# Six weight buffers with every piece scaled on VectorE, the activation cast on ScalarE, and a new order of steps

## The edit

The ring gets six places and the gate and up buffers four each instead of six. All 24 scalings run on VectorE and the 16 casts on ScalarE. The warm-up matmuls become 17, 4, 1, 2 in place of 15, 2, 1, 1. The order of steps is new on the four engines; the work of each job on TensorE is as before. Loads and the head of each engine's table are shown; the cut parts are further orders of the same steps.

```diff
-RING = 5
-GU_RING = 6
+RING = 6
+GU_RING = 4
     "sp": (
-        "xload.0 identload.0 xload.1 xload.2 xload.3 load.204 load.205 load.0 load.1 load.200 load.100 "
-        "load.202 load.203 decload.0 maskload.0 load.2 load.3 load.4 load.5 load.6 load.201 load.101 load.7 "
-        "load.102 load.103 load.8 load.9 load.300 load.10 load.11 load.104 load.12 load.105 load.106 load.13 "
-        "load.14 load.301 load.15 load.107 store.0 store.1 store.2 store.3 "
+        "xload.0 identload.0 xload.1 xload.2 xload.3 load.204 load.205 load.202 load.0 load.1 load.2 load.3 "
+        "decload.0 maskload.0 load.4 load.5 load.200 load.201 load.6 load.100 load.7 load.101 load.300 "
+        "load.203 load.102 load.8 load.9 load.10 load.11 load.301 load.12 load.103 load.13 load.104 load.14 "
+        "load.15 load.105 load.106 load.107 store.0 store.1 store.2 store.3 "
     "pe": (
-        "warm.0 xt.0 warm.1 xt.1 warm.2 xt.2 warm.3 v.0 xt.3 v.1 ffn.0 q.0 k.0 ffn.1 k.1 ffn.2 q.1 ffn.3 k.2 "
-        "ffn.4 v.2 ffn.5 k.3 ffn.6 q.2 ffn.7 q.3 ffn.8 v.3 ffn.9 score.0 kt.0 ffn.10 kt.1 ffn.11 kv.0 new.0 "
+        "warm.0 xt.0 warm.1 xt.1 warm.2 xt.2 warm.3 v.0 xt.3 v.1 ffn.0 v.2 ffn.1 k.0 ffn.2 k.1 q.0 ffn.3 q.1 "
+        "ffn.4 q.2 k.2 q.3 v.3 ffn.5 k.3 ffn.6 kt.0 score.0 kt.1 ffn.7 kv.0 ffn.8 kt.2 ffn.9 new.0 ffn.10 "
...
     "act": (
-        "tables.0 xh.0 x8.0 w_high.204 w_high.205 xh.1 x8.1 scale.0 x8.2 xh.2 vtok.0 w_high.200 xh.3 x8.3 "
-        "scale.100 vtok.1 w_high.202 gate.0 up.0 gelu.0 w_high.203 scale.2 scale.3 gate.1 up.1 gelu.1 scale.4 "
+        "tables.0 xh.0 x8.0 w_high.204 w_high.205 x8.1 xh.1 x8.2 xh.2 w_high.202 vtok.0 xh.3 x8.3 vtok.1 "
+        "gate.0 gelu.0 up.0 vtok.2 gate.1 gelu.1 up.1 cast.0 w_high.200 cast.1 w_high.201 up.2 gate.2 gelu.2 "
...
     "dve": (
-        "bn.0 angles.0 norm.0 bn.1 bn.2 bn.3 norm.1 xl.0 norm.2 w_low.204 norm.3 w_low.205 xl.1 round.0 "
-        "scale.1 xl.2 round.1 w_low.200 xl.3 round.100 w_low.202 decay.0 mul.0 rotk.0 cast.0 round.2 act.0 "
+        "bn.0 angles.0 bn.1 norm.0 bn.2 norm.1 bn.3 norm.2 xl.0 w_low.204 w_low.205 norm.3 xl.1 scale.0 xl.2 "
+        "round.0 w_low.202 xl.3 scale.2 scale.1 round.2 round.1 scale.3 round.3 decay.0 scale.4 mul.0 round.4 "
...
-SCALED_BY_DVE = [n for kind, n in steps("dve") if kind == "scale"]
-SCALED_BY_ACT = [n for kind, n in steps("act") if kind == "scale"]
+SCALED = [n for kind, n in steps("dve") if kind == "scale"]
-WARM = (15, 2, 1, 1, 0)
+WARM = (17, 4, 1, 2, 0)
...
-                if kind == "scale":
-                    slot, count = slot_of(n)
-                    act.wait_ge(piece_in[slot], count)
-                    nc.scalar.activation(piece_of(n), ring[:, slot, :], ACT.Copy, scale=F8).then_inc(act_scaled, 1)
...
+                if kind == "cast":
+                    act.wait_ge(act_bf, n + 1)
+                    if n == 0:
+
+                        act.wait_ge(decayed, 2)
+                    nc.scalar.activation(act8[:, n, :], up[:, n % GU_RING, :], ACT.Copy, scale=F8).then_inc(act_f16, 1)
...
-                    nc.vector.tensor_scalar(piece_of(n), ring[:, slot, :], F8, None, ALU.mult).then_inc(dve_scaled, 1)
+                    nc.vector.tensor_scalar(piece_of(n), ring[:, slot, :], F8, None, ALU.mult).then_inc(piece_scaled, 1)
...
-                if kind == "cast":
-                    dve.wait_ge(act_bf, n + 1)
-                    if n == 0:
-
-                        dve.wait_ge(decayed, 2)
-                    nc.vector.tensor_scalar(act8[:, n, :], up[:, n % GU_RING, :], F8, None, ALU.mult).then_inc(act_f16, 1)
```

More of the change, by code:

```diff
@@ L151, in build @@
         ring = at(128, "ring", [P, RING, PIECE], F32)
[L152 to L155, removed]
+        xin = at(152, "xin", [P, C, DIM], F32)
+        xn = at(160, "xn", [P, C, DIM], F32)
+        gate = at(160, "gate", [P, GU_RING, T], BF16)
+        up = at(164, "up", [P, GU_RING, T], BF16)
         q_rot = at(168, "q_rot", [P, G, 2, T], F32)
@@ L204, in build @@
         wp_hi_ready, low_ready = sem("wp_hi_ready"), sem("low_ready")
-        act_scaled, dve_scaled, piece_ready = sem("act_scaled"), sem("dve_scaled"), sem("piece_ready")
+        piece_scaled, piece_ready = sem("piece_scaled"), sem("piece_ready")
         job_done = [sem(f"job_done{b}") for b in range(BANKS)]
@@ L236, in scaled @@
         def scaled(n):
-            if n in SCALED_BY_DVE:
-                return dve_scaled, SCALED_BY_DVE.index(n) + 1
-            return act_scaled, SCALED_BY_ACT.index(n) + 1
+            return piece_scaled, SCALED.index(n) + 1
         def released(n):
```

## The program it belongs to

```python
xn = layernorm(x)                       # x: (8, 512, 512)
q, k, v = split(xn @ w_qkv.T)           # 16 heads of 32
q, k = lrpe(q, theta), lrpe(k, theta)   # concat[x cos, x sin]
# lightning attention in chunks of 128:
#   scores = (q k^T) * diag_decay;  o = scores v + (q * q_decay) state
#   state  = block_decay * state + (k * k_decay)^T v
s = attention(q, k, v) @ w_proj.T
# feed-forward of the same xn, operands rounded to float8_e4m3:
a = gelu(f8(xn) @ f8(w_gating[0])) * (f8(xn) @ f8(w_gating[1]))   # hidden 2048
g = silu(f8(a) @ f8(w_linear))
out = x + s * g
```

## Where the time went without the edit

| what | before |
|---|---|
| device time, three executions | 140.84, 141.34, 151.68 us; median 141.34 |
| profiled execution: its own time | 140.84 us |
| profiled execution: span of the slowest core (core 5) | 139.1 us |
| spans of the 8 cores | 130.0 to 139.1 us |
| busy on the slowest core: PE, DVE, ACT | 124.9, 86.4, 70.8 us |
| moved by DMA | 19.73 MB, mean 142 GB/s |
| PE waiting for up to 2.4 us at a time on ACT `up`, on ACT `gate` | 2.4, 1.9 us in all |

### Profiler output for the unedited kernel

One profiled execution on the slowest core, in us unless ns is written; L12 is line 12 of the kernel. 1 busy time (PEld: TensorE's weight loads), 2 busy tenths in 40 slices (PEclk: granted clock), 3 DMA queues, 4 the chain that ended last, 5 costly groups with the idle time before them and its releaser, 6 DMA issues.

```text
span 139.1 us, 2955 instructions; the slowest of 8 cores (130.0 to 139.1 us)
## 1 busy us (share of the span) xinstructions
PE 124.9 (90%) x1223; PEld 81.4 (59%) x1223; DVE 86.4 (62%) x188; ACT 70.8 (51%) x108; POOL 4.0 (3%) x14
## 2 busy tenths in 40 slices
PE   6935999999948999969999967989999999999992
PEld 2312776867716576646667433949576548756481
DVE  0899916499912987529827295998966092541423
ACT  4065839969244768359346656983740313103030
POOL 1233000000000000000000000000000000000000
PEclk9998579999997799999999999999999999999999
DMA  4999999981479999970000799600000000011012
GB/s 109 157 319 299 191 319 244 332 293 44 123 117 244 296 359 220 282 311 16 0 0 0 231 285 302 247 5 5 2 5 5 0 0 5 0 75 75 17 63 75
DMA packets 6781, 19.73 MB, mean 142 GB/s; under 512 B 1008, under 2 KB 1520, under 8 KB 6768
## 3 DMA queue, kind: packets, MB, share of 16 engines
q1 hardware_dynamic: 6480, 19.53, 48.7%
q10 hardware_dynamic: 288, 0.00, 0.1%
HBM read 18.49 MB, written 1.05 MB: 140 GB/s over the span
## 4 chain that ended last, share of the span: by engine, by line
PE 43%; DMA 37%; DVE 6%; SPq 4%; ACT 4%; issue 3%; DVEq 0%; ACTq 0%
DMA ring<-in_w_gating 14%; DMA ring<-in_w_linear 9%; PE s_ps L711 8%; DMA kdec<-in_kdec 8%; DMA ring<-in_w_qkv 7%; PE gate_ps L697 5%; PE up_ps L697 5%; PE s_ps L637 4%; PE y_ps L672 4%; PE gate_ps L624 3%; PE up_ps L624 3%; SPq L310 2%; PE y_ps L684 2%; PE s_ps L612 2%; PE s_ps L597 2%
## 5 line engine op out<-in xcount | busy, mean ns | idle before, releaser
L624 PE MATMUL gate_ps<-x,wg 128*128 128x512 fp8e4 x64 | 16.5, 380 | 2.4 <-ACT gate L392 1.9
L624 PE MATMUL up_ps<-x,wg 128*128 128x512 fp8e4 x64 | 16.5, 379 | 2.5 <-ACT up L392 2.4
L366 ACT ACTIVATE wg<-ring 128x1024 f16<-128x1024 f32 x10 | 10.5, 1057 | 11.0 <-DMA ring<-in_w_gating 11.0
L497 DVE TENSOR_TENSOR st<-s_ps,mask 128x512 int32<-128x512 int32 x16 | 10.9, 684 | 4.5 <-PE y_ps L684 4.2
L624 PEld LDWEIGHTS up_ps<-x,wg 128*128 128x128 f16 x64 | 5.9, 98 | 10.9 <-ACT up L392 4.7
L469 DVE TENSOR_TENSOR wl<-ring,wh 128x1024 fp32r<-128x1024 f32 x6 | 7.3, 1222 | 6.7 <-ACT wh L361 6.7
L392 ACT ACTIVATE gate<-gate_ps 128x512 bf16<-128x512 f32 x16 | 9.4, 589 | 3.4 <-PE gate_ps L624 3.4
L624 PEld LDWEIGHTS gate_ps<-x,wg 128*128 128x128 f16 x64 | 5.3, 98 | 9.5 <-issue 4.4
L395 ACT ACTIVATE gate<-gate 128x512 bf16<-128x512 bf16 x16 | 10.1, 630 | 0.3
L366 ACT ACTIVATE wl<-ring 128x1024 f16<-128x1024 f32 x7 | 7.4, 1058 | 4.4 <-DMA ring<-in_w_linear 4.4
L392 ACT ACTIVATE up<-up_ps 128x512 bf16<-128x512 f32 x16 | 9.4, 587 | 0.0
(11 more groups left out here) (117 smaller groups left out, 229.7 us busy)
## 6 DMA issues: line engine op xcount, KB each, us to landing
ring<-in_w_gating SPq DMA_DIRECT2D x16, 512.0 KB, 9.4
ring<-in_w_linear SPq DMA_DIRECT2D x8, 512.0 KB, 8.9
ring<-in_w_qkv SPq DMA_DIRECT2D x6, 512.0 KB, 8.9
xin<-in_x SPq DMA_DIRECT2D x4, 256.0 KB, 5.0
ring<-in_w_proj SPq DMA_DIRECT2D x2, 512.0 KB, 9.6
out<-res SPq DMA_DIRECT2D x3, 256.0 KB, 2.0
qdec<-in_qdec SPq DMA_DIRECT2D x1, 256.0 KB, 8.2
kdec<-in_kdec SPq DMA_DIRECT2D x1, 256.0 KB, 10.5
```

Source lines behind the costliest of these rows:

```text
L366: nc.scalar.activation(piece_of(n), ring[:, slot, :], ACT.Copy, scale=F8).then_inc(act_scaled, 1)
L497: nc.vector.tensor_tensor(st[:, :, g, :].bitcast(I32), s_ps[:, :, g * CH:(g + 1) * CH].bitcast(I32), mask[:, :].rearrange("p (b i) -> p b ...
L624: ins = nc.tensor.matmul(ps[:, :], wg8[:, n, i, kb, :], x8[:, :, kb, :], start=kb == 0, stop=kb == KB - 1)
```

## A guess before measuring

TensorE, busy nine tenths of the span, was taken as the bound. Of about 7 us that slow cores lose, a bit more than half was counted on: 141.3 - 4.1 = 137.2 us, range 132.5 to 142.0 us.

## On the chip

The device time of the kernel after is 147.88 us in the median (134.9 to 148.5) against 150.2 us (138.65 to 151.81) for the kernel before.

The account below looks back on a forecast made before the run.

Parts of the forecast that it names:

- Core 6 at full clock is the floor, and the loss of the slow cores is what can be won: Core 6 needs 130.0 us, core 5 139.1 us; about 7 of the 9 us between them were traced to waits and clock.
- the 130.0 us of the best core: Core 6's span at full clock; with 1.7 us between span and time it set the floor at 131.7 us.
- ScalarE came late because its table holds scalings that wait for DMA, and the change takes them off: Near 40 us TensorE waits 2.42 us for `up`; 17 scalings, 18.0 us, leave ScalarE, and 16 casts come.
- fetches one piece further ahead: Loads of weight pieces: the change issues them one piece earlier; no size of its own was given.
- More warm-ups in the head's gaps: Head, before the first v job: warm-ups fill gaps; half pace there loses 2.6 us over three groups of four matmuls.
- The engines' sums: VectorE gains 11.7 us, gives up 4.6 us, reaching about 93.5 us; ScalarE loses 18.0 us, gains at most 16.9 us.
- The rival of the prediction: VectorE, busy between 80 and 100 us, delays the `ffn` steps: about 145 us; slower by over 2% had chance 0.17.
- the term it was put down to: Scalings taken off ScalarE, so TensorE's 2.42 us wait near 40 us and about 2 us of lower clock go.

Follow-up runs that it names:

- the early decay tables: Kernel before with the two decay table loads issued right behind load 200, ahead of load 100, all else as before: 1.002 (0.998 to 1.007).
- the three runs side by side: Against the kernel before, on one chip: ring of six and new warm-ups, old orders 0.973; whole change 0.962; kernel after with old assignment and old warm-ups 0.967.

## Afterwards

### Why the prediction was right in direction and wrong in its reason

**The main cause of the measured outcome is the sixth place of the weight ring.** Put alone into the old kernel it gave a ratio of 0.985 (0.979 to 0.991), and with the new warm-ups 0.973 (0.968 to 0.978), where the whole change gave 0.966 (0.955 to 0.977) and, on the chip of that second run, 0.962. With five places, the load of gating piece 6 waited until 32 to 37 us, depending on the core, for the place of weight piece 203; with six it was issued by 23 to 26 us. ScalarE, where the scaling of that piece stands ahead of the copy `up` that TensorE needs, had waited 2.3 to 4.4 us for it and now did not wait at all, and TensorE's idle time between the first v job and the `lin` step was 1.0 us instead of 3.6 us, as low as in the whole change (1.1 us). That run was held at a clock of 0.81 for part of the time, which may shorten waits by itself, but with five places six cores held at 0.81 too still idled 3.4 us. The new order adds to the ring: ring and order with neither the new warm-ups nor the swap of engines gave 0.967 (0.960 to 0.974). The shares overlap, and the new order with a ring of five was not run, so how much of the 3.4% the order would give alone is open.

**"Core 6 at full clock is the floor, and the loss of the slow cores is what can be won": right for the most part.** The mean span of the eight cores fell from 134.6 to 128.9 us. Of these 5.7 us, 3.1 us are the stretch from the first v job to `lin` counted at full clock (84.9 to 81.8 us), most of it idle time, and 1.4 us are less time at half clock in it (2.1 to 0.6 us lost). On the slow core that the prediction priced, it put the half clock at 2.6 us in the head and 2 us behind the wait near 40 us; the clock records say 2.6 and 1.7 us. But the 130.0 us of the best core was no floor: it too lost 1.8 us to waits, and the best core after took 126.3 us.

**"ScalarE came late because its table holds scalings that wait for DMA, and the change takes them off": the step that failed.** With all scalings on VectorE and nothing else changed, the kernel took 1.004 of the time before (1.000 to 1.009). TensorE's waits for `up` were gone, but waits of up to 3.02 us stood in their place, for VectorE's rounding of a piece that had landed some 8 us earlier: VectorE, with 17 scalings more and its order unchanged, was busy for 8.8 of the 9.0 us from 33 to 42 us and came to it late. With the swap undone in the new kernel it took 131.6 to 132.7 us beside 138.6 us before, so the gain stayed. The scaling ahead of `up` cost time only because its piece came late, and the ring was why: the prediction read the last link of the wait, ScalarE's `up`, and not the queue of the loads behind it. It named the larger ring in half a sentence, "fetches one piece further ahead", and gave it no price.

**"More warm-ups in the head's gaps", beside a loss there of 2.6 us on the slow core: worth little.** The first v job ran at half pace on four cores before and slowly on two after, but the warm-ups alone were worth 0.5% (0.995, 0.991 to 1.000), 0.7 us. The wait ahead of the first v job is for weights and stayed: after, it is 0.3 to 2.2 us long, and on all eight cores it ends 0.1 us behind ScalarE's high half of the second weight piece.

**The engines' sums: near.** VectorE was forecast at 93.5 us and showed 91.7 us, with 0.685 us for a scaling where 0.690 was assumed. ScalarE's cast took 0.623 us, not the 1.057 us taken as a bound, so ScalarE fell to 64.1 us. The rival of the prediction, VectorE as the engine in front of the `ffn` steps, did not show up in the kernel after: between the first v job and `lin` its trace shows no wait of TensorE on VectorE on any core. It did show up where the scalings were moved without the new order, near 40 us, with waits of 0.6 to 3.0 us on seven of the eight cores.

**The size and the time: the ratio near, the time outside its range.** Forecast were 137.2 of 141.3 us, a ratio of 0.971; measured was 0.966. That the ratio is so near is in part luck, as the term it was put down to gives nothing alone. The executions with an undisturbed clock, 134.9 to 135.0 us, lie in the range of 132.5 to 142.0 us, but the median of 147.88 us lies above it. The sum stood on the median of three executions, 141.3 us, though one of the three had taken 151.68 us; over 13 executions the median of before came to 150.2 us. The term that was put at nothing is the lower clock that some cores are granted in many executions (a mean of 0.82 to 0.84): it is worth 10 to 13 us and was there before and after alike.

**What holds the kernel up now.** On the slowest core of the kernel after, the first projection piece sits in the ring: its high half waits 7.34 us on ScalarE for the last v job, and the ring stands still meanwhile. So the second one is issued only at 58.25 us. Its high half stands ahead of `k_tok` on ScalarE, and TensorE waits 2.32 us for `k_tok` and runs on at half pace (1.89 us for four matmuls). On six of the eight cores TensorE waits there, for 0.3 to 2.3 us. The chain of waits of that trace in order of time (start, duration):

```profile
55.54 1.07 ACT wp_hi L358
56.63 1.24 DVE wp_lo L468
58.25 8.33 DMA ring<-in_w_proj
...
67.57 0.61 ACT act L394
68.72 0.76 PE kv_ps L654 x50
```

and ScalarE's waits on that core:

```profile
ACT wp_hi L358 <- PE s_ps L605: 7.3, 1, 7.3
...
ACT wp_hi L358 <- DMA ring<-in_w_proj: 3.5, 1, 3.5
```

It is the same pattern as before, a place of the ring that is freed late in front of a step that TensorE needs. Moving that step was not tried.

### What to carry to other kernels

When an in-order engine waits for DMA in front of work that the bottleneck needs, look at when that transfer was issued and for what the issue waited, before the work is given to another engine. Moved work also makes a queue where it goes: the 17 scalings moved alone gave 1.004, with TensorE waiting for VectorE in place of ScalarE, while one more place in the ring gave 0.985. And when a wait comes back at the same time on the clock, look at whether it is the same one: was the piece late, or the engine? A piece whose release comes late (here a low half that stands behind much other work of VectorE) shuts the ring for all pieces behind it, so count how many loads stand behind it and compare that with the number of places. And a time on eight cores is forecast as a ratio, since the granted clock moved the medians of both kernels by 10 to 13 us, while the change itself was worth 5.

### What the runs showed of the hardware

TensorE's clock did not only take its two levels of 2.4 and 1.2 GHz. On the chip that ran the scalings on VectorE, the early decay tables, the ring of six and the new warm-ups, each alone, and on the chip of the three runs side by side, the records show 0.81 of full speed for 4.0 to 15.2 us at a time, beginning between 20 and 57 us of the span. It came by pairs of cores: with the scalings on VectorE cores 4 and 5 had it for 15.2 us from 27 us on, cores 2 and 3 for 10.1 us from 21 us on, and cores 6 and 7 never. Core 5 with the ring of six in stretches of 2 us (columns: PE, PEld, DVE, ACT, POOL busy, granted clock, DMA share, GB/s), and then the matmuls of core 6 of that run in its chain of waits:

```profile
28.00:30.00 2.00, 2.00 (x9) 1.00 (x8) 1.96 (x6) 1.09 (x2) 0.00 (x0) 0.81 1.03 320
...
36.00:38.00 2.00, 2.00 (x9) 1.69 (x8) 1.32 (x4) 0.86 (x2) 0.00 (x0) 0.81 1.06 154
```

```profile
30.51 1.07 PE gate_ps L624 x4
...
45.99 0.88 PE gate_ps L624 x4
```

Four matmuls take 1.07 us in that stretch and 0.88 us behind it, a factor of 0.82. The Trainium skill, page "TensorE: Matmul & The Clock Gate", Part 1, describes, for the whole die, a peak-current limit of 13/16 of the clock once three cores of a die run dense matmuls, held while the load lasts. The value agrees with the 0.81 here. The rest does not: with the scalings on VectorE it ended after 15.2 us on core 5 with TensorE still busy, and of the four cores of that die two had it and two did not, so here the measurement decides.

The half clock behind short waits came on top of the waits: before, 2.1 us were lost to it in the mean of the stretch, beside 3.6 us of idle time; 1.2 us of them stood in the first jobs, behind the waits of the head, and 0.9 us behind the waits near 40 us. With the scalings on VectorE, after a wait of 3.02 us for VectorE, four matmuls took 1.91 us instead of about 1.03. The same page, section "HAM oscillation — how this bites in real kernels", says that waits for DMA between groups of matmuls can throttle the engine, so that the next group starts cold. The trace before agrees: core 5 waited 2.42 us at the end of a chain that began with a late piece, and the first four matmuls of the job behind it took 1.93 us, where the same group took 1.27 us at 35.79 us.
